# A graph network's edge stage and adjacency stage: operands placed in PSUM, fp32 adding up, straight window code

## The edit

In the edge stage z stays in its PSUM bank (the addition writes it back there, and softplus and the logarithms read it there), the exponential of the gate and the lane numbers lie in bank 6, and the turned one-hots are bf16 in bank 5 beside the turned payload. The messages are no longer split into three bf16 parts: ScalarE widens the one-hot to fp32 and TensorE adds the fp32 messages up. TensorE's products wait for softplus of two steps before, since that frees the bank. In the first stage and the adjacency stage the tables of numbers that VectorE compares with, and a one, are copied to PSUM. The loop over windows is written out, the chunks beyond the eighth of a window come at its third place instead of its end, the accumulator is split 416 + 384, each part in a bank, and the last product closes the sum instead of a product with zeros. The first two loads of payload are issued ahead of the weights. The residual is added on VectorE in the fifth layer instead of on GpSimd at the end.

```diff
-        M = views(adj, [("p3", TILES * 3 * FEAT, bf16), ("lane", P, f32),
+        M = views(adj, [("p3", TILES * 3 * FEAT, bf16), 
                         ("lane_i", P, i32), ("pay", 4 * 4 * PAYLOAD, f32), ("gq", 2 * 512, f32),
-                        ("oh", 4 * 256, bf16), ("oht", 2 * 256, bf16), ("et", 4 * P, f32), ("w_edge", 2 * P, f32), ("z", 2 * 512, f32),
+                        ("oh", 4 * 256, bf16), ("oht", 2 * 256, bf16), ("et", 4 * P, f32), ("w_edge", 2 * P, f32), ("wide", 2 * 512, f32),
                         ("ab", 2 * 512, f32), ("ln", 2 * 512, f32), ("gate", 2 * 256, f32), ("val", 2 * 256, f32),
-                        ("hm", 256, f32), ("m1", 256, bf16), ("m2", 256, bf16), ("m3", 256, bf16),
+                        ("hm", 2 * 256, f32),
...
+        oht_out = bank(5, 256).bitcast(bf16)
+        et_out = bank(5)[0:2 * PAYLOAD, 256:512]
+        gates = bank(6, 256)
+        lane = bank(6)[:, 256:256 + P]
...
+        one = bank(6)[:, 128:129]
+        pair_no = bank(6)[:, 160:160 + PAIRS // 2 + 1].bitcast(i16)[:, 0:PAIRS]
+        edge_no = bank(6)[:, 384:512].bitcast(i16)
+        number = ps[:, 1024:2048].bitcast(i16).rearrange("p (n c) -> p n c", c=BLOCK)
+        lane_no = bank(7).bitcast(i16).rearrange("p (n c) -> p n c", c=STILL)
+
+        def adj_acc(b, h):
+            lo, hi = PARTS[h]
+            return ps[:, 1024 * b + 512 * h:1024 * b + 512 * h + WIN * (hi - lo)]
...
+            for b in range(2):
+                sp.dma_start(payload[:, b, :, :], edges[:, BATCH * b:BATCH * (b + 1), :]).then_inc(s_e32[b], 16)
...
-            g.tensor_tensor(xs, xs, hs, ALU.add).then_inc(s_rest, 1)
-            pool.wait_ge(s_rest, 1)
-            g.tensor_tensor(xs, xs, vecs[:, 2:3, :].broadcast_to([P, TILES, FEAT]), ALU.add).then_inc(s_rest, 1)
...
-                dve.tensor_tensor(oh_lo[:, b, :, :], iota_at,
+                dve.tensor_tensor(oh_lo[:, b, :, :], lane_no,
...
-                                         B["less"][:, ds(w, 1)], iota_at[:, :, 0:2], ALU.add, ALU.is_equal)
+                                         B["less"][:, ds(w, 1)], lane_no[:, :, 0:2], ALU.add, ALU.is_equal)
...
-            with v.Fori(0, WINDOWS // RUN) as i:
-                first, count, before = window_trip(v, i * RUN)
-                nearby(0, i * RUN, first)
-                low_rows(0, i * RUN)
-                for s in range(RUN):
-                    b, w = s % 2, i * RUN + s
-                    for k, c in enumerate(plain):
-                        still_row(w, first, c, k)
-                        if s + 1 < RUN:
-                            if k == 0:
-                                first_next = trip_value(v, w + 1, 0)
-                            elif k == 3:
-                                nearby(1 - b, w + 1, first_next)
-                            elif k == 1:
-                                count_next = trip_value(v, w + 1, 1)
-                    if s + 1 < RUN:
-                        before_next = trip_value(v, w + 1, 2)
-                        v.wait_ge(s_free, w * 2 + 2)
-                        low_rows(1 - b, w + 1)
-                    with v.Fori(0, count) as j:
-                        late_low(w, first, before, j)
-                        for a in range(2):
-                            late_row(first, j, a)
-                    if s + 1 < RUN:
-                        first, count, before = first_next, count_next, before_next
+            first, count, before = window_trip(v, 0)
+            nearby(0, 0, first)
+            low_rows(0, 0)
+            for w in range(WINDOWS):
+                b, more = w % 2, w + 1 < WINDOWS
+                for k, c in enumerate(plain):
+                    if k == TURN:
+                        with v.Fori(0, count) as j:
+                            late_low(w, first, before, j)
+                            for a in range(2):
+                                late_row(first, j, a)
+                    still_row(w, first, c, k)
+                    if more:
+                        if k == 0:
+                            first_next = trip_value(v, w + 1, 0)
+                        elif k == TURN:
+                            nearby(1 - b, w + 1, first_next)
+                            count_next = trip_value(v, w + 1, 1)
+                            before_next = trip_value(v, w + 1, 2)
+                if more:
+                    v.wait_ge(s_free, w * 2 + 2)
+                    low_rows(1 - b, w + 1)
+                    first, count, before = first_next, count_next, before_next
...
+                    link(dve.tensor_tensor(x_g, x_g, hs[:, tt, :], ALU.add))
+                    link(dve.tensor_tensor(x_g, x_g, vecs[:, 2:3, :].broadcast_to([P, n, FEAT]), ALU.add))
...
-                        M["lane"].unsqueeze(1).broadcast_to(big), M["tile_at"][:, ds(i * 8 + (2 * k + h), 1)],
+                        lane.unsqueeze(1).broadcast_to(big), M["tile_at"][:, ds(i * 8 + (2 * k + h), 1)],
...
-                dve.tensor_tensor(pair_of("z", b, 512), bank(4 + 3 * b), pair_of("gq", b, 512),
+                dve.tensor_tensor(bank(4 + 3 * b), bank(4 + 3 * b), pair_of("gq", b, 512),
...
-                z3, ln3 = by_chunk("z", b, P), by_chunk("ln", b, P)
+                z3, ln3 = bank(4 + 3 * b).rearrange("p (c w) -> p c w", w=P), by_chunk("ln", b, P)
...
-                hm, m1, m2, m3 = M["hm"], *(pair_of(m, b, 256) for m in ("m1", "m2", "m3"))
                 v.wait_ge(s_gt, i * 4 + (k + 1))
-                dve.tensor_tensor(hm, pair_of("gate", b, 256), pair_of("val", b, 256), ALU.mult).then_inc(s_hm, 1)
                 v.wait_ge(s_sc, i * 4 + (k + 3))
-                v.wait_ge(s_hm, i * 4 + (k + 1))
-                dve.tensor_copy(m1, hm).then_inc(s_m1, 1)
-                v.wait_ge(s_m1, i * 4 + (k + 1))
-                dve.tensor_tensor(hm, hm, m1, ALU.subtract).then_inc(s_r1, 1)
-                v.wait_ge(s_r1, i * 4 + (k + 1))
-                dve.tensor_copy(m2, hm).then_inc(s_m2, 1)
-                v.wait_ge(s_m2, i * 4 + (k + 1))
-                dve.tensor_tensor(m3, hm, m2, ALU.subtract).then_inc(s_m3, 1)
+                dve.tensor_tensor(pair_of("hm", b, 256), gates, pair_of("val", b, 256), ALU.mult).then_inc(s_hm, 1)
...
+            def window_copy(w):
+                act.wait_ge(s_free, (w + 1) * 2 + 2)
+                for h, (lo, hi) in enumerate(PARTS):
+                    last = a.copy(A3[:, lo:hi, ds(w * WIN, WIN)],
+                                  adj_acc(w % 2, h).rearrange("p (k d) -> p k d", d=WIN))
+                last.then_inc(s_adj, 1)
...
-                a.copy(pair_of("oht", b, 512), bank(5))
-                a.copy(pair_of("et", b, 2 * P)[0:2 * PAYLOAD, :], bank(6, 2 * P)[0:2 * PAYLOAD, :]).then_inc(s_ct, 1)
+                a.copy(pair_of("oht", b, 512), oht_out)
+                a.copy(pair_of("et", b, 2 * P)[0:2 * PAYLOAD, :], et_out).then_inc(s_ct, 1)
...
+            def widened(i, k):
+
+                act.wait_ge(s_oh3, i * 4 + (k + 1))
+                act.wait_ge(s_sc, i * 4 + (k + 3))
+                a.copy(pair_of("wide", k % 2, 512), M["oh"][:, 512 * (k % 4):512 * (k % 4 + 1)]).then_inc(s_wide, 1)
...
-            def products(b, low, slot, start):
-                for lo in range(0, MOV, 512):
-                    n = min(512, MOV - lo)
-                    last = mm(adj_acc[b][:, lo:lo + n], low, oh_mv[:, slot, lo:lo + n], start=start, stop=False)
+            def products(b, low, slot, start, stop):
+                for h, (lo, hi) in enumerate(PARTS):
+                    last = mm(adj_acc(b, h), low, oh_mv[:, slot, WIN * lo:WIN * hi], start=start, stop=stop)
                 return last
 
-            with pe.Fori(0, WINDOWS // RUN) as i:
-                count, before = trip_value(pe, i * RUN, 1), trip_value(pe, i * RUN, 2)
-                for s in range(RUN):
-                    b, w, k = s % 2, i * RUN + s, 0
-                    pe.wait_ge(s_adj, w + 1)
-                    pe.wait_ge(s_lo, w + 1)
-                    for c in range(STILL):
-                        if c in ASIDE:
-                            q = ASIDE.index(c)
-                            pe.wait_ge(s_aside, w * 2 + (q + 1))
-                            products(b, oh_lo[:, b, :, c], RING + 2 + q, False).then_inc(s_free, 1)
-                        else:
-                            pe.wait_ge(s_oh, w * PLAIN + (k + 1))
-                            products(b, oh_lo[:, b, :, c], k % RING, c == 0).then_inc(s_chunk, 1)
-                            k += 1
-                        if s + 1 < RUN and c == 4:
-                            count_next = trip_value(pe, w + 1, 1)
-                        if s + 1 < RUN and c == 6:
-                            before_next = trip_value(pe, w + 1, 2)
-                    with pe.Fori(0, count) as j:
-                        for a in range(2):
-                            pe.wait_ge(s_late, (before + j) * 2 + (a + 1))
```

(120 more changed lines are left out.)

29 lines of the change are left out of this document (10 added, 19 removed).

## What the kernel has to compute

```python
h = relu(layernorm(x)); x = x + mean_dst(h[src]) @ W_l + b_l + h @ W_r + last_edge(e16 @ W_e + b_e)
h = relu(layernorm(x)); x = x + segment_sum((h @ W)[src] * norm, dst) + b
h = relu(layernorm(x)); x = x + three rounds of (segment_sum(h[src], dst) / deg) @ W.T   # deg with self loops
h = relu(layernorm(x))
z = concat([h[src], h[dst], edge_attr_32])
m = segment_sum(sigmoid(z @ W_f + b_f) * softplus(z @ W_s + b_s), src)
x = x + h + batchnorm(m) * gamma + beta
```

## Where the time went without the edit

| what | value |
|---|---|
| time, median of 3 | 2423.44 us (2421.85 to 2423.99) |
| profiled execution | 2423.04 us, span 2420.3 us |
| busy over the span | PE 74%, DVE 70%, ACT 49%, POOL 74% |
| 210 to 700 us (most of the adjacency stage) | PE 380.08, DVE 387.70, ACT 390.53, POOL 380.87 us busy, granted clock 0.94 |
| 700 to 1160 us (its end, and the layers) | PE 425.70, DVE 186.87, POOL 352.65 us busy, granted clock 0.97 |
| 1240 to 2400 us (edge stage) | PE 858.60, DVE 868.66, ACT 655.53, POOL 874.64 us busy, granted clock 0.72 |
| chain that ended last | issue 23.1%, POOL L396 20.0%, PE L1060 7.6%, L1094 6.4%, L1099 6.4% |

### Profiler output for the unedited kernel

One profiled execution on the slowest core, in us unless ns is written; L12 is line 12 of the kernel. 1 busy time (PEld: TensorE's weight loads), 2 busy tenths in 40 slices (PEclk: granted clock), 3 DMA queues, 4 the chain that ended last, 5 costly groups with the idle time before them and its releaser, 6 DMA issues.

```text
span 2420.3 us, 50282 instructions
## 1 busy us (share of the span) xinstructions
PE 1801.7 (74%) x12717; PEld 1218.1 (50%) x12797; DVE 1685.5 (70%) x4031; ACT 1197.0 (49%) x2058; POOL 1789.4 (74%) x1733
## 2 busy tenths in 40 slices
PE   0620888888886999999977777777777777777774
PEld 0620444444443555555555556555656555555553
DVE  8998877778777354212357777777777777777776
ACT  3103888788885101000155555555555555555552
POOL 1787777777777777777777777777777777777773
PEclk7555999999998999999967776777676777777675
DMA  9111101111111111111122222222222222222235
GB/s 279 28 28 55 24 19 25 29 25 28 25 29 38 26 30 29 26 29 28 27 72 63 61 62 64 61 64 61 62 63 61 62 60 63 63 61 63 61 58 35
DMA packets 148914, 124.00 MB, mean 51 GB/s; under 512 B 95712, under 2 KB 133840, under 8 KB 148821
## 3 DMA queue, kind: packets, MB, share of 16 engines
q0 software_dynamic: 55184, 73.72, 12.7%
q1 hardware_dynamic: 90420, 48.47, 7.8%
q10 hardware_dynamic: 3216, 0.82, 0.1%
HBM read 91.51 MB, written 31.37 MB: 51 GB/s over the span
## 4 chain that ended last, share of the span: by engine, by line
PE 29%; POOL 25%; issue 23%; DVE 10%; DVEq 5%; DMA 3%; SPq 2%; ACT 1%; POOLq 0%; ACTq 0%
POOL adj L396 20%; PE ps L1060 8%; PE ps L1094 6%; PE ps L1099 6%; POOL table_e L365 4%; DVEq L228 3%; DVE arena L587 3%; PE ps L1249 2%; SPq L291 2%; DMA adj<-table_q,adj 2%; PE ps L1252 2%; POOL adj L373 1%; PE ps L1140 1%; PE ps L1139 1%; DVE arena L598 1%
## 5 line engine op out<-in xcount | busy, mean ns | idle before, releaser
L396 POOL DMA_INDIRECT adj<-table_q,adj x856 | 870.7, 1017 | 281.4 <-issue 267.8
L365 POOL DMA_INDIRECT table_e<-payload,edge_at x806 | 848.5, 1053 | 304.6 <-issue 245.1
L1060 PE MATMUL ps<-arena 128*128 128x288 bf16 (+1 forms) x1911 | 431.9, 352 | 184.1 <-DVE arena L587 160.0
L1249 PE MATMUL ps<-adj 68*128 68x256 f32 x856 | 395.1, 554 | 203.0 <-issue 125.1
L1060 PEld LDWEIGHTS ps<-arena 128*128 128x128 bf16 x1960 | 209.3, 141 | 376.5 <-DVE arena L587 234.6
L783 DVE TENSOR_TENSOR adj<-ps,adj 128x512 f32<-128x512 f32 x214 | 148.0, 692 | 232.3 <-DMA adj<-table_q,adj 126.1
L1252 PEld LDWEIGHTS ps<-adj 128*128 128x128 bf16 x2568 | 250.3, 126 | 108.9 <-issue 60.0
L1252 PE MATMUL ps<-adj 128*128 x2568 | 296.2, 271 | 0.0
L587 DVE TENSOR_SCALAR arena<-arena 128x800 bf16<-128x800 int16 x588 | 242.6, 443 | 68.2 <-PE ps L1060 41.6
L1249 PEld LDWEIGHTS ps<-adj 68*128 68x128 f32 x856 | 173.0, 251 | 232.1 <-issue 206.3
L1000 ACT ACTIVATE adj<-adj 128x256 f32<-128x256 f32 x214 | 89.1, 416 | 281.5 <-DVE adj L796 281.5
(11 more groups left out here) (228 smaller groups left out, 2784.5 us busy)
## 6 DMA issues: line engine op xcount, KB each, us to landing
table_e<-arena SPq DMA_DIRECT2D x1, 14552.0 KB, 49.5
adj<-table_e SPq DMA_DIRECT2D x214, 68.0 KB
payload<-in_edges SPq DMA_DIRECT2D x62, 221.0 KB, 2.5
adj<-table_q,adj POOLq DMA_INDIRECT x856
table_e<-payload,edge_at POOLq DMA_INDIRECT x806
table_q<-adj SPq DMA_DIRECT2D x6, 256.0 KB, 3.2
arena<-in_x ACTq DMA_DIRECT2D x1, 800.0 KB, 5.8
out_x<-arena SPq DMA_DIRECT2D x1, 448.0 KB
```

The source lines that it names most:

```text
L365: g.indirect_dma_start(out=table_e, out_offset=bass.IndirectOffsetOnAxis(ap=at, axis=0), in_=payload[:, b, c, :], in_offset=None).then_inc ...
L396: g.indirect_dma_start(out=pair_of("gq", k % 2, 512)[:, P * c:P * (c + 1)], out_offset=None, in_=table_q, in_offset=bass.IndirectOffsetOnA ...
L1060: last = mm(adj_acc[b][:, lo:lo + n], low, oh_mv[:, slot, lo:lo + n], start=start, stop=False)
L1249: mm(bank(4 + 3 * b)[:, P * c:P * (c + 2)], pair_of("et", b, 2 * P)[0:2 * PAYLOAD, P * (c // 2):P * (c // 2 + 1)], w_edge, start=True, sto ...
```

## Timing with the edit

Faster: a run takes 3.5% less time than it did.

The kernel takes 2339.22 us, median of four executions (2331.89 to 2339.82), against 2423.32 us before: a ratio of 0.9647 with an interval of 0.9627 to 0.9666. The profiled execution of after is its fastest, 2331.89 us with a span of 2330.1 us; the other three took 2338.77 to 2339.82 us at a mean granted clock of 0.761 to 0.765 where the profiled one had 0.779. So the two traces show 90 us of difference, some 6 us more than the medians.

The account below looks back on a forecast made before the run. The prediction took GpSimd's gathers to pace the edge stage, and window-loop boundaries, closing products and payload scatters to bound the front. It summed 2423 - 45 (edge stage) - 40 (front) = 2338 us, range 2290 to 2390.

Parts of the forecast that it names:

- 45 us in the edge stage: Edge stage: the step falls from 5.35 to 5.14 us over 214 steps, 45 us gained.
- 40 us ahead of it: Stages before the edge stage: straight window code, dropped closing products, shorter scatters and earlier payload together gain 40 us.
- The reading: Edge stage: GpSimd's four gathers set the 5.35 us step; a gather takes 1.20 us beside two-SBUF-operand operations, 0.95 beside PSUM-reading addition.
- moved operands and dropped operations: Edge-stage loop: every two-SBUF-operand VectorE operation gets a PSUM operand and four are dropped; ideally the stage is 75 us shorter.
- The estimate for fp32 adding up: Edge stage, TensorE: four fp32 products replacing twelve bf16 ones cost 0.3 to 0.7 us more a step.
- the ideal 5.00 us: Edge-stage step with all four gathers at 0.95 + 0.30 us; the forecast itself took 5.14 us.
- The front: Stages ahead of the edge stage, counted as 40 us gained.
- six loop boundaries: Adjacency stage: VectorE and TensorE stand still 3.86 us at a window-loop boundary; removing six gains about 25 us.
- the closing products of the adjacency stage: Adjacency stage, TensorE: dropping these products gains 5 us.
- the scatters, which end as late, shrink along: Adjacency stage, GpSimd: payload scatters shorten with TensorE's path; one took 1.38 us beside a comparison that will read PSUM.
- The earlier loads of payload: Front: loading the first payload earlier gives a few us more.
- The other side: Edge stage: new waits lower TensorE's clock to 0.6, its 5.7 us step paces, costing 75 us, near 2458 us; slower 0.07.

## Review

### Why the prediction was right in its total and where a step of it missed

**The total.** The forecast was 2338 us, in 2290 to 2390; measured 2339.22 us. It is the sum of two parts, 45 us in the edge stage and 40 us ahead of it; the traces show 53 + 34 (+ 3 at the end) for a profiled execution that is 7 us faster than the median. Both parts were close. The reason given for the first held; most of the reason given for the second was wrong, and that its size came near was luck.

**The edge stage: mechanism right.** The reading was that GpSimd, with four gathers of 1.018 us and their fixed 0.30 us a step, sets the pace, and that a gather is long where a VectorE operation with two SBUF operands runs beside it. The gather went to 0.943 us with not one over 1.02 us, and four times 0.075 us is 0.30 us against a step that fell by 0.27 us, from 5.35 to 5.08; longer idle times ahead of the gathers took back the rest, 0.03 us, half of it waits for VectorE's addition. This is the main cause of the measured outcome: 53 of the 90 us between the traces.

**How that divides.** The prediction named moved operands and dropped operations together and gave no split. With the lane numbers, z and the gate's exponential alone put back in SBUF the kernel took 2343.35 us and the gather 0.968 us: 0.10 of the 0.30 us a step. With four operations like the dropped ones put back, reading SBUF, the gather took 0.972 us, 0.12 us a step, and with only the two casts of them 0.947 us: so the two dropped subtractions account for about as much as the moved operands. Both together were not put back in one kernel. Of the rest, 0.03 us is a shift of the undisturbed gather itself (median 0.952 to 0.944 us) with no cause found, and 0.05 us was not attributed.

**What the prediction didn't see.** Dropping the four operations had a second use. With the same four reading PSUM the gathers stayed at 0.943 us, yet the kernel took 2385.21 us and the step 5.28 us: GpSimd sat idle 0.28 us a step beyond its fixed 0.30 us a gather, 0.18 us of it for VectorE's addition, which itself waited for TensorE. No such run is an exact counterpart of the split, since the four operations also delay the release of the gate's one buffer in PSUM, of which the kernel before had two in SBUF. But it shows that the loop through VectorE and TensorE was the next limit.

**TensorE: size just over the estimate, and all but tied with GpSimd.** The estimate for fp32 adding up was 0.3 to 0.7 us a step more; it was 0.72 us (0.69 to 1.41 us). The forecast put the step 0.14 us over the ideal 5.00 us, and it came to 0.08 us over. With half of the adding up left out the step fell by 0.02 us, to 5.06 us, which is GpSimd's own pace, and one execution took 2322.97 us, 16 us less than the median. In the profiled execution TensorE was busy 851.52 of 950 us at a mean clock of 0.71 from 1300 to 2250 us. With the first payload loaded later and nothing else changed, an execution of 2339.47 us had 0.67 there; TensorE was busy 873.13 us, the chain stayed on it from 1400 to 2200 us, and the step was 5.12 us. So TensorE costs 5 to some 12 us (an estimate: 214 steps of 0.02 to 0.06 us), the more the lower the granted clock, and at 0.67 it holds the step as much as GpSimd does.

**The front: the failed step.** The prediction counted about 25 us for six loop boundaries and 5 us for the closing products of the adjacency stage as if TensorE's path set the beginning of the edge stage, and thought that the scatters, which end as late, shrink along, since the comparisons beside them in that stage would read PSUM. The adjacency stage became 99 us shorter, not 30, and that was worth next to nothing: with this code alone in the kernel before, the time was 2420.62 us, a ratio of 0.9997 (0.9987 to 1.0007), and the first gather started 2.2 us earlier. The scatters ended at 1229.8 us, as late as TensorE's path, and nothing in the window code shortens them; in that stage their rate went from 75 to 76 in 100 us only, although one of them had taken 1.38 us beside such a comparison. The 34 us came from the scatters themselves, mostly in the first stage, where VectorE's operations with two SBUF operands had stretched transfers to 2.30 and once 5.02 us: with the first stages' tables back in SBUF the last scatter was 13.5 us later and the kernel took 13.8 us more than one with them in PSUM on the same chip, although that one loaded the first payload later. The earlier loads of payload, put back to their old place alone, changed nothing that can be told (2338.34 us), since GpSimd then waits 11 us less for the list of rows to gather, which VectorE makes. GpSimd's own timeline adds up to the 34 us: its first scatter starts 10.8 us earlier, its 856 transfers ahead of the edge stage take 858.1 instead of 903.0 us, 44.9 us less, and its idle time between them is 21.7 us longer, nearly all of it the wait for that list, which it had not had to wait for before. Of the 44.9 us, 31.5 came back with the tables in SBUF; of the other 13.4, some 8 are a shift of the undisturbed transfer (0.967 to 0.958 us, an estimate over 856), and the cause of the rest stays open.

**The other side.** The rival was a loop that TensorE paces at 5.7 us a step and a clock of 0.6, 2458 us in all. TensorE did come to pace the loop where the clock was 0.67, but at 5.12 us a step; the clock of 0.6 did not come. With four operations too many on VectorE the kernel took 2385.21 us, as near as any run came.

### What to carry to other kernels

Where GpSimd issues indirect DMAs on the path, look for VectorE operations with two SBUF tensor operands beside them and put one operand in PSUM, but count the loop through the other engines too: here GpSimd's own pace was 5.06 us a step, TensorE's 5.12 us at a clock of 0.67, and four more operations on VectorE, none of which slowed a gather, made it 5.28 us. When two engines end a stage together, the chain of waits names only one of them; a gain on that one is worth what the slack of the other allows, here 2 us of 100 at the start of the next stage and nothing that can be told in the total. A long gain in an early stage that doesn't show in the total is to be looked for as idle time of the engine that finished early.

### What the runs showed of the hardware

- Which of the two starts first matters. With the edge stage's operands back in SBUF all 90 gathers over 1.02 us had started while a VectorE operation with two SBUF operands was running; of the 499 others none took over 0.95 us, although such an operation began during 335 of them. Nor is each gather of the first kind long: 148 of 238 were not. So five such operations a step, some 2.2 us of work, added 0.10 us to four gathers, while a single scan of 1.63 us stretched one transfer by 1.35 us, and another by nothing (0.97 us).
- A cast of 256 fp32 to bf16 took 0.29 us from SBUF and 0.42 us from PSUM (medians), and the faster one cost the gathers almost nothing (0.947 against 0.943 us). The Trainium skill, "SBUF — State Buffer", section "Who interferes with whom", counts casts among the operations that can take the pair of ports shared with GpSimd; here the loss, with two casts a step, was 0.01 to 0.02 us a step.
- The undisturbed gather had a median of 0.952 us in the kernel before and 0.944 us after, 0.03 us a step or some 7 us in all. It stayed at 0.952 us with the window code alone changed and at 0.944 us with the edge stage's operands put back in SBUF, so neither of these makes it; its cause stays open.
